# Attention and mixture of experts on one core: who writes the second copy of a normalised row

**Profile.** The page is one execution under the profiler, slowest core; times in us unless marked ns, Lnnn a source line. Parts: engine busy times, 40 slices in busy tenths (PEclk is TensorE's granted clock), DMA queues, the critical chain, the costliest instruction groups (busy, mean ns, idle before and its releaser), DMA issues.

```text
span 448.0 us, 8599 instructions
## 1 busy us (share of the span) xinstructions
PE 363.3 (81%) x2234; PEld 259.2 (58%) x2256; DVE 234.7 (52%) x659; ACT 197.6 (44%) x397; POOL 183.8 (41%) x361
## 2 busy tenths in 40 slices
PE   0177988888789889873139999999999999999991
PEld 0045444455445444322127888888888888888870
DVE  6776796888678857656962332322232322232320
ACT  3325777776567646787313222223222223222220
POOL 6661363377646534576411222233222233222232
PEclk9997999999799979885559999999999999999997
DMA  6676888988977785331420333333333333333222
GB/s 197 153 150 110 228 230 200 256 192 250 221 231 169 173 243 164 107 121 50 174 72 25 51 58 49 58 48 47 48 57 48 55 51 47 47 56 50 35 23 23
DMA packets 46209, 51.16 MB, mean 114 GB/s; under 512 B 18659, under 2 KB 39267, under 8 KB 46179
## 3 DMA queue, kind: packets, MB, share of 16 engines
q1 hardware_dynamic: 37299, 39.64, 34.9%
q0 software_dynamic: 7152, 9.34, 13.2%
q10 hardware_dynamic: 1728, 1.82, 1.3%
HBM read 31.51 MB, written 16.69 MB: 108 GB/s over the span
## 4 chain that ended last, share of the span: by engine, by line
PE 58%; DMA 13%; DVE 10%; POOL 6%; issue 6%; SPq 4%; ACT 2%; POOLq 0%; ACTq 0%
PE bank L898 25%; PE bank L916 15%; DMA qst<-negT 10%; PE bank L908 4%; DVE wlo L1306 3%; PE bank L720 3%; PE bank L733 3%; PE bank L697 3%; PE bank L694 2%; PE bank L886 2%; DMA qparts_d<-qp 2%; POOL slots_d L545 2%; SPq L315 1%; SPq L282 1%; PE bank L773 1%
## 5 line engine op out<-in xcount | busy, mean ns | idle before, releaser
L660 POOL DMA_INDIRECT out_rows<-ys,meta x39 | 60.9, 1561 | 155.5 <-DVE ys L1537 149.3
L1251 DVE TENSOR_REDUCE negm<-bank 128x4 f32<-128x512 f32 x128 | 84.3, 682 | 27.6 <-PE bank L697 23.9
L1530 DVE TENSOR_TENSOR gat<-bank,sil 128x512 f32<-128x512 f32 x39 | 27.0, 692 | 112.5 <-PE bank L898 112.5
L967 ACT ACTIVATE prob<-bank 128x512 f32<-128x512 f32 x128 | 73.0, 596 | 27.4 <-PE bank L720 22.0
L916 PE MATMUL bank<-w,gT 128*128 x312 | 73.9, 380 | 0.8 <-ACT gT L1171 0.8
L1165 ACT ACTIVATE sil<-bank 128x512 f32<-128x512 f32 x39 | 23.3, 598 | 105.8 <-PE bank L898 105.8
L898 PE MATMUL bank<-whi,xhi 128*128 x156 | 60.3, 468 | 1.2 <-ACT xhi L1159 1.2
L916 PEld LDWEIGHTS bank<-w,gT 128*128 128x128 f32 x312 | 56.3, 190 | 7.1 <-issue 1.0
L697 PEld LDWEIGHTS bank<-kst,qst 125*128 125x128 bf16 x512 | 42.2, 103 | 25.0 <-issue 5.4
L720 PE MATMUL bank<-qst,kst 128*128 128x512 bf16 x107 | 43.2, 409 | 13.5 <-DMA qst<-negT 11.5
L697 PE MATMUL bank<-kst,qst 125*128 125x128 bf16 x512 | 52.6, 229 | 0.5 <-issue 0.2
(11 more groups left out here) (121 smaller groups left out, 479.3 us busy)
## 6 DMA issues: line engine op xcount, KB each, us to landing
xs<-slots_d SPq DMA_DIRECT2D x39, 129.0 KB, 2.0
w<-in_w1T SPq DMA_DIRECT2D x8, 512.0 KB
w<-in_w3T SPq DMA_DIRECT2D x8, 512.0 KB
w<-in_w2T SPq DMA_DIRECT2D x8, 512.0 KB
qparts_d<-qp SPq DMA_DIRECT2D x16, 192.0 KB, 4.4
qst<-qparts_d SPq DMA_DIRECT2D x16, 192.0 KB
qst<-qparts_d SPq DMA_DIRECT2D x16, 128.0 KB
vblk<-in_v SPq DMA_DIRECT2D x16, 128.0 KB
```

The lines of the kernel that those rows point to most:

```text
L660: pool.indirect_dma_start(out, IndirectOffsetOnAxis(ap=meta[:, r4, 0:1].bitcast(I32), axis=0), ys[:, r4, :], None, compute_op=ALU.add).the ...
L967: act.activation(prob[:, k, :], ps_e[k % 2][:, :], ACT.Exp, scale=SCALE).then_inc(exp_done, 1)
L1251: dve.tensor_reduce(negm[:, b % 2, g * G:(g + 1) * G], ps_s[(8 * b + g) % 3][:, :].rearrange("p (h t) -> p h t", h=G), AX.X, ALU.max, nega ...
L1530: dve.tensor_tensor(gat[:, u, :], ps_h3[u][:, :], sil, ALU.mult).then_inc(g_done, 1)
```

**Starting point.**

| what | value |
|---|---|
| median of three runs | 450.33 us |
| profiled execution | 449.8 us |
| its span, first to last instruction | 448.0 us |
| PE matmul busy | 363.3 us (81%) |
| VectorE (DVE) busy | 234.7 us (52%) |
| ScalarE (ACT) busy | 197.6 us (44%) |
| GpSimd (POOL) busy | 183.8 us (41%) |
| mean granted TensorE clock | 0.92 |

**Task.**

```
x = x + attention(layernorm(x), ctx, ctx)        # 32 query heads, 8 key/value heads, head size 8
xn = layernorm(x)
probs = softmax(xn @ gate_w.T)                   # 8 experts
weights, experts = top_k(probs, 2), weights normalised to sum 1
x = x + sum over the 2 experts of  w2[e] @ (silu(w1[e] @ xn) * (w3[e] @ xn)) * weight
```

**Change tried.** ScalarE's normal2 writes both copies of each row by two activations with the same input, scale and bias; the semaphore norm2 counts after the second. SyncE's copy_rows, its nine calls and the three semaphores are gone, and scatter waits for norm2 where it waited for row_copied.

```diff
-        x2_ready, row_copied, tok_put = sem("x2_ready"), sems("row_copied", 3), sem("tok_put")
+        x2_ready, tok_put = sem("x2_ready"), sem("tok_put")
-            def copy_rows(p):
-                lo, hi = UNITS[p]
-                sp.wait_ge(norm2, hi)
-                first, last = lo % 4, lo % 4 + hi - lo
-                sp.dma_start(rows[:, first:last, 1, 0:D], rows[:, first:last, 0, 0:D]).then_inc(row_copied[p % 3], 16)
@@ the passes of SyncE
-                if i % 2 == 0 and 0 <= i - 4 < B - 2:
-                    copy_rows((i - 4) // 2)
@@ after them
-            copy_rows(6)
             store_x2(15)
-            copy_rows(7)
-            copy_rows(8)
@@ scatter, GpSimd
                     pool.wait_ge(pos_step, POS * (p + 1))
-                    pool.wait_ge(row_copied[p % 3], 16 * (p // 3 + 1))
+                    pool.wait_ge(norm2, hi)
                     pool.wait_ge(w_step, 3 * (p + 1))
@@ normal2, ScalarE
-                act.activation(rows[:, b % 4, 0, 0:D], x2[:, b % 2, :], ACT.Identity, scale=rs2[:, 1, b:b + 1],
-                               bias=rs2[:, 4, b:b + 1]).then_inc(norm2, 1)
+                for k in range(TOPK):
+                    m = act.activation(rows[:, b % 4, k, 0:D], x2[:, b % 2, :], ACT.Identity, scale=rs2[:, 1, b:b + 1],
+                                       bias=rs2[:, 4, b:b + 1])
+                m.then_inc(norm2, 1)
```

**Estimate beforehand.** In attention PE waits about equally often for the maxima's landing (SyncE's queue) and ScalarE's exponentials; the expert loop can't move. +0.25 - 0.75 - 0.35 = -0.85 us from 450.33 gives 449.5 us; own range 448.2 to 451.2, wide 447.0 to 453.8.

**Outcome.** The edit saved 0.52% of the run time.

The changed kernel took 447.35 us (median of 22 runs), the kernel before 450.15 us in 22 runs beside it. The ratio is 0.9948 (95% interval 0.9923 to 0.9973): a gain of 2.3 us, between 1.2 and 3.5. Twelve more runs later gave a ratio of 0.9969 (0.9924 to 1.0014), with a median of 450.49 us against 449.31 beside it, so that set alone doesn't show a gain. A ratio uses only the executions within 1.5% of the lowest of their kernel and a median uses all of them, so the text gives both where they disagree. The plain means of all runs (34 of the changed kernel, 102 of the kernel before) are 448.5 and 450.2 us, a gain of 1.6 us with an interval of 1.1 to either side. The forecast was 449.5 us, a gain of 0.85, with a range from 447.0 to 453.8: the sign was right, the size probably too small.

The account below looks back on a forecast made before the run.

Parts of the forecast that it names:

- The loop and the hand-over: Expert loop can't move; two added activations in the hand-over before it taken as nothing, 1.0 us if cover is gone.
- The removed wait of scatter: GpSimd's scatter waits for norm2 instead of the copy; the removed wait ended last nowhere, so 0.
- SyncE's issue, -0.75 us: Pass 11: without the copy's issue the transfer of the maxima goes out 0.75 us earlier, all gain; bounds 0 and 1.0.
- The transfer queue, -0.35 us: Pass 5: without 256 KB ahead, the maxima may land 1.2 us earlier, PE's readiness caps the gain at 0.35; bounds 0, 4.8.
- ScalarE, +0.25 us: Odd passes: sixteen added activations, 8.0 us in all, cost 0.25 us, only at pass 9; bounds 0 and +8.0.
- 1.65 and 0.35 us left: Passes 3 and 5: PE's 1.65 us idle against a 0.7 shift, and 0.35 left before the landing; nothing lost.
- the 1.65 us of cover: Pass 15: 1.65 us between DVE's last normalised row and GpSimd's residual; ScalarE takes 1.0 of it, nothing lost.
- the 9.5 that was named as a sign: Sign that the forecast is right: ScalarE about 9.5 us busier, from 16 activations at 0.60.
- the 27.2 and 21.4 us: PE's waits at line 720 before the change: 27.2 us for the maxima's landing, 21.4 us for ScalarE's exponentials.
- Rival 2: Queue relief real at each landing, including 1.2 us at pass 7: -3.0 us, 447.3 us; chance 0.17.
- under 5 us from issue: Sign that the forecast is wrong: maxima landing in under 5 us from issue behind the former copies.
- Rival 1: End of odd passes: ScalarE takes the transfer's place, seven passes lose 0.7 us each: 455.2, or 452.8 with half; chance 0.23.

Follow-up runs that it names:

- tiny_copy: Changed kernel with SyncE's nine copies kept but cut to 2 KB each, scatter waiting for them: 448.83 us, ratio 0.9987 to the kernel before.
- copy_kept: Changed kernel with SyncE's 256 KB copy put back, writing the same values again, scatter waiting for it: 449.99 us, ratio 1.0000 to the kernel before.
- fat_copy: Changed kernel plus one 768 KB transfer per unit to an unread DRAM tensor in the copy's place, scatter waiting: 455.83 us, ratio 1.0153 to before.
- after_again: The changed kernel unaltered, run again later as a yardstick: 450.49 us, ratio 0.9969 to the kernel before.
- no_second: Kernel before without copy or second write, leaving out the second copy's weight: 446.46 us, ratio 0.9828; run again (_again) 446.76 us, 0.9895.
- four_tiny: Changed kernel with four 2 KB SyncE transfers per unit in the copy's place: 454.44 us, ratio 1.0127 to the kernel before.

**Why the prediction was nearly right.**

**The loop and the hand-over.** Right. The expert loop kept its length, and VectorE's last block of splits is 8.52 us in both profiles. It begins at 216.28 and nothing of ScalarE's holds it.

**The removed wait of scatter.** Right. The same engine's slot numbers still let the scatter go:

```profile
202.63 1.27 POOL L534 DMA_INDIRECT slots_d<-rows,slot  x1 [2.02 <-DVE slot L1330]
```

**SyncE's issue, -0.75 us.** Right in place and about right in size. At pass 11 the delay is 0.63 us less than in tiny_copy, which differs by that issue and 2 KB alone, and the first product behind the pass comes 0.9 us earlier after its source than in tiny_copy, 0.6 earlier than before. The step took one place only; at pass 7 the delay fell as well, from 1.02 to 0.66 us, but the product behind it came no earlier (8.39 and 8.40 us).

**The transfer queue, -0.35 us.** Right in place, and probably too small. The step put the bytes at pass 5. There the product waited for the landing 7.10 us after its source before and 7.62 in copy_kept, and not for the landing, at 5.87 and 6.92 us, in the two executions of the changed kernel: 0.2 to 1.8 us earlier. At pass 7 the landing was as late as before, as the step said. What it took too lightly is its proof, one slice of a microsecond in which the DMA engines' share was 0.52. In fat_copy the product behind pass 7, which comes after that slice, is 9.66 us after its source and waits for the landing, while in copy_kept it comes at 8.69 and doesn't, so bytes issued in pass 6 can reach it; a mean share of 0.5 over 16 engines doesn't say that each of them is dry. In the time of the kernel the 256 KB are worth 0.6 to 1.2 us by tiny_copy and copy_kept, not clear of zero, and at most the 2.9 of fat_copy. The Trainium skill ("DMA: Bandwidth & Descriptors", section "Queues, rings and completion order") states that each engine takes descriptors in ring order. fat_copy agrees in that its landings behind passes 5 and 11 are later, by 1.1 and 1.2 us for 512 KB, about half of what the 1.2 us per 256 KB worked out by that rule would give.

**ScalarE, +0.25 us.** Right for the kernel that has the copy (copy_kept: 0, within 1.9 us), probably too small for the one that hasn't. The step compared ScalarE's new end with the old landing at each boundary, and the other steps of the same change move that landing. In the changed kernel ScalarE is what PE waits for at passes 3 and 5, where the forecast had 1.65 and 0.35 us left, while at pass 9, where it named ScalarE, the landing ended the wait by 0.90 us. At pass 15 the 1.65 us of cover were gone too, as in after_again:

```profile
199.44 0.72 POOL L505 TENSOR_TENSOR x<-att,xres 128x256 f32<-128x256 f32 x1 [0.40 <-DVE att L1256]
```

GpSimd's last residual now waits 0.40 us for VectorE, before it came straight out of GpSimd's own chain. ScalarE's 1.0 us alone doesn't do it: copy_kept has the same second writes and no such wait. The rest is the stretch at the lower clock behind the product at 190.78, for which the forecast had no term. The busy time of ScalarE rose by 6.3 us and not by the 9.5 that was named as a sign: the list counts overlapping activations once.

**The rows it started from.** The trace of the kernel before holds 107 of the 128 exponent products, so the 27.2 and 21.4 us of the earlier trace rows are too low by an unknown part; in copy_kept, whose trace holds all 128, they are 36.4 and 25.4.

**The sum.** -1.1 and +0.25 were forecast. By the ratios, taking the copy away from a kernel with one write gives -4.7 us (no_second_again) or more, by its medians -2.6, and the second writes then take 1 to 5 us back; the sum measured is -2.3. So both terms were probably too small, with opposite signs, and part of the agreement of the sum is luck. Rival 2 (the queue relief is real, 447.3) has its time met by the median of the first 22 runs, but its mechanism holds only in part: the 1.2 us that it expected behind pass 7 didn't come, and no landing behind the former copies released PE under 5 us from issue (6.0 to 7.7 in the changed kernel). Rival 1 (ScalarE takes the transfer's place) is the mechanism by which a part is given back. The forecast's own range of 448.2 to 451.2 missed the first median, the wide one held it.

**What to carry to other kernels.**

Where two engines race to the same point, price each part of a change against the times that the other parts leave behind, and not against the old ones. In a queue that works in order, ask of each transfer what urgent small one stands behind it: it can pay for the issue and for the bytes, even where the engines' mean share looks half empty. A shorter wait isn't an earlier landing: measure from the transfer's source. And size an effect of 0.5% from many runs only; use single profiles to see who waits.

**What the runs showed of the hardware.**

The granted clock of one and the same kernel differs from execution to execution: the mean over the span went from 0.921 to 0.943 in the 27 runs of the changed kernel that its ratios use, with times from 444.1 to 450.9 us. The higher the clock, the shorter the time, on the whole (correlation -0.65; a fitted line gives 2.4 us less for 0.01 more). The pair of passes shown above (20.9 us at 1.00, 24.6 us at 0.83) is where one such stretch at the lower level sits or doesn't. This scatter of several us is larger than the effect of the change.

The issue of a transfer holds SyncE about equally long whatever its bytes: 0.70 us in the middle for 2 KB in tiny_copy and 0.59 in four_tiny, 0.69 for 256 KB in copy_kept, 0.58 for 768 KB in fat_copy. A transfer made small is hardly cheaper to issue.

In attention's last pass PE's idle time for ScalarE was followed by different clocks: after 1.15 and 1.19 us of it (no_second, no_second_again) 1.00, after 1.11 us (before) 0.68; after 2.15 and 2.14 us (the changed kernel's two profiles) 0.50, after 2.13 (copy_kept) and 2.15 us (tiny_copy) 0.70 and 0.68.
